# Row sums begun among the first weights, one scale for x, five weights split inside the first layer, and its first two row tiles aggregated together

**Profile.** One profiled execution on the slowest core, in us unless ns is written; L12 is line 12 of the kernel. 1 busy time (PEld: TensorE's weight loads), 2 busy tenths in 40 slices (PEclk: granted clock), 3 DMA queues, 4 the chain that ended last, 5 costly groups with the idle time before them and its releaser, 6 DMA issues.

```text
span 2391.4 us, 33792 instructions
## 1 busy us (share of the span) xinstructions
PE 2272.1 (95%) x12812; PEld 1156.5 (48%) x12812; DVE 1421.7 (59%) x2651; ACT 561.3 (23%) x743; POOL 194.9 (8%) x312
## 2 busy tenths in 40 slices
PE   8475999999999999999999999999999999999997
PEld 4333555554555555555554555555555554444443
DVE  5695555554466667777667466666666667333233
ACT  2594222222122221121124221222222223200000
POOL 0601110111000000000000000000000000011111
PEclk9787999999999999999999999999999999999998
DMA  8394767664044444444446034444444445134332
GB/s 294 141 393 173 249 231 247 237 216 149 1 150 115 123 119 117 119 115 117 116 111 205 1 115 118 117 118 119 118 121 121 121 110 164 50 135 148 138 134 98
DMA packets 121165, 345.72 MB, mean 145 GB/s; under 512 B 22047, under 2 KB 55839, under 8 KB 103171
## 3 DMA queue, kind: packets, MB, share of 16 engines
q1 hardware_dynamic: 106306, 293.46, 38.3%
q0 software_dynamic: 14768, 51.03, 6.2%
HBM read 210.34 MB, written 76.39 MB: 120 GB/s over the span
## 4 chain that ended last, share of the span: by engine, by line
PE 84%; DVE 5%; ACT 3%; issue 2%; POOL 2%; SPq 2%; DMA 1%; DVEq 0%; ACTq 0%; POOLq 0%
PE bank L787 46%; PE bank L727 22%; PE bank L700 7%; PE bank L712 5%; PE bank L748 2%; ACT junk L861 2%; SPq L450 2%; PE bank L645 1%; POOL xn L568 1%; DVE cmax L1244 1%; POOL xt L568 1%; ACT arow L943 0%; DMA v<-in_L_gnn_Wk 0%; DMA columns<-blocks 0%; DVE pT L1184 0%
## 5 line engine op out<-in xcount | busy, mean ns | idle before, releaser
L787 PE MATMUL bank<-v,pT 128*128 128x512 f16 x5376 | 1191.6, 380 | 3.9 <-issue 2.2
L787 PEld LDWEIGHTS bank<-v,pT 128*128 128x128 f16 x5376 | 524.6, 98 | 602.3 <-issue 8.0
L727 PE MATMUL bank<-xT,qT 128*128 128x512 f16 (+1 forms) x3168 | 617.4, 354 | 0.5 <-DVE qT L1221 0.5
L727 PEld LDWEIGHTS bank<-xT,qT 128*128 128x128 f16 x3168 | 293.2, 98 | 312.3 <-DVE qT L1221 1.0
L700 PE MATMUL bank<-w,xT 128*128 128x512 f16 x1056 | 241.1, 389 | 11.8 <-DVE v L1168 10.5
L903 ACT ACTIVATE pT<-columns 128x1408 f16<-128x1408 f32 x80 | 110.2, 1377 | 563.8 <-DMA columns<-blocks 563.8
L943 ACT ACTIVATE arow<-arow,negmax,const 128x2708 f32<-128x2708 f32 x44 | 116.3, 2643 | 371.1 <-DVE negmax L1262 196.4
L1122 DVE STREAM_TRANSPOSE blocks<-arow 128x2688 f32<-128x2688 f32 x40 | 119.1, 2978 | 121.2 <-ACT arow L943 121.2
L1197 DVE SCALAR_TENSOR_TENSOR pT<-bank,ascale,pT 128x512 f16<-128x512 f32 x132 | 89.8, 682 | 151.6 <-ACT pT L925 150.9
L700 PEld LDWEIGHTS bank<-w,xT 128*128 128x128 f16 x1056 | 104.5, 100 | 144.9 <-issue 23.7
L1244 DVE TENSOR_REDUCE cmax<-arow 128x1 f32<-128x512 f32 (+1 forms) x264 | 158.8, 615 | 2.5
(11 more groups left out here) (184 smaller groups left out, 1306.9 us busy)
## 6 DMA issues: line engine op xcount, KB each, us to landing
arow<-in_adj SPq DMA_DIRECT2D x71, 1354.0 KB, 6.7
columns<-blocks SPq DMA_DIRECT2D x640, 88.0 KB, 2.1
turned_adjacency<-pT SPq DMA_DIRECT2D x22, 1376.0 KB, 5.7
pT<-turned_adjacency SPq DMA_DIRECT2D x22, 1376.0 KB, 5.7
x_rows<-xn POOLq DMA_DIRECT2D x66, 256.0 KB, 2.4
x_turned<-xt SPq DMA_DIRECT2D x264, 64.0 KB, 4.6
xr<-x_rows POOLq DMA_DIRECT2D x66, 256.0 KB, 3.1
blocks<-x_turned SPq DMA_DIRECT2D x36, 256.0 KB, 5.2
```

Of the source, the lines that this page charges most:

```text
L727: last = nc.tensor.matmul(b[:, 0:w], qT[:, s, qh, k, :], xT[:, xh, k, 512 * c:512 * c + w], start=(n == 0), stop=(n == 3 * KD - 1))
L787: last = nc.tensor.matmul(out_bank[s][:, :], pT[:, s, ph * TILES + k, :], v16[:, k, vh, :], start=(k == 0 and ph + vh == 0), stop=(k == TI ...
```

**Timings so far.**

- time, median of 3 runs: 2396.46 us (2392.91 to 2397.57)
- the profiled execution: time, span: 2392.99 us, 2391.4 us
- TensorE (PE) busy over the span: 2272.1 us, 95%
- VectorE (DVE) busy: 1421.7 us, 59%
- ScalarE (ACT) busy: 561.3 us, 23%
- GpSimd (POOL) busy: 194.9 us, 8%
- 60 to 80 us: PE busy, granted clock: 0.00 us, 0.54
- 80 to 100 us: 11.24 us, 0.61
- 140 to 160 us: 18.94 us, 1.00
- 160 to 180 us: 3.49 us, 0.68
- 180 to 200 us: 3.67 us, 0.59
- 200 to 220 us: 12.58 us, 0.62
- 220 to 240 us: 19.97 us, 1.00

**Computes.**

```python
def _L0_gnn_ref(x, adj, W, b):
    deg = adj.sum(axis=1)
    dis = (deg + EPS) ** (-0.5)
    a_norm = dis[:, None] * adj * dis[None, :]
    h = a_norm @ x
    return h @ W.T + b

def _L1_gnn_ref(H, A, W_Q, W_K, W_V):
    scores = jnp.einsum('nd,md->nm', H @ W_Q, H @ W_K) * A * scale
    return jax.nn.softmax(scores, axis=1) @ (H @ W_V)

def _L2_gnn_ref(x, spatial_encoding, edge_encoding, Wq, bq, Wk, bk, Wv, bv):
    q = x @ Wq.T + bq
    k = x @ Wk.T + bk
    v = x @ Wv.T + bv
    a = q @ k.T * scale + spatial_encoding + edge_encoding
    return jax.nn.softmax(a, axis=-1) @ v

def _L3_gnn_ref(x, adjacency, node_degree, W, b):
    a_hat = adjacency + jnp.eye(n)
    dinv = jax.lax.rsqrt(node_degree)
    pooled = (dinv * a_hat * dinv) @ x + x
    return jax.nn.relu(pooled @ W + b)

deg = jnp.maximum((adj != 0).astype(jnp.float32).sum(-1), 1.0)
x = _layernorm(x + _L0_gnn_ref(x, adj, ...))
x = _layernorm(x + _L1_gnn_ref(x, adj, ...))
x = _layernorm(x + _L2_gnn_ref(x, adj, adj, ...))
x = _layernorm(x + _L3_gnn_ref(x, adj, deg[..., None], ...))
```

**Patch.** Adjacency tiles are summed in another order, four ahead of the first turning of x and five during it; tiles 0 and 1 stay in the buffer from which they are aggregated. All x tiles share one scale, which ScalarE and VectorE apply as they split a turned tile, and GpSimd no longer touches x. Only V0 is split ahead of the first layer; M1, M2 and V1 to V3 follow as five units, one per three row tiles of the first layer: largest magnitude, maximum across partitions, scale, high half, low half, store. M2 and the turned V2 are parked in DRAM until then. The power for the degrees is taken in two parts (18 and 4 tiles), and the maximum ahead of the aggregation goes through TensorE. Row tiles 0 and 1 are aggregated together, group by group. Turned rows for the second layer come back through 5 buffers and no longer 10.

```diff
-SUM_SLOTS = 6
+SUM_SLOTS = 8
 SQ = 32
 PROJECTED = TILES // 3
-SUMMED_AT = (7, 14)
+SUMMED_AT = {3: 4, 7: 5, 11: 6, 15: 7, 19: 8}
+UNITS = 5
+MOST = 18
...
+        EARLY = [(2, 0), (3, 1), (4, 2), (5, 3), (6, 0), (7, 1), (8, 2), (9, 3), (0, 0), (1, 1)]
+        SUM_ORDER = EARLY + [(t, 4 + (t - 10) % 4) for t in range(10, TILES)]
+        FIRST_FREE = {4: 5, 5: 10, 6: 16, 7: 20}
...
-        WQ1, WK1, WV2T, WK1T, WQ2, WK2, W0, W0T, WV1, WV2, W3 = range(11)
-        M2_SLOT, WQ1T, M1_SLOT = WK1, WQ2, WK2
-        final = [W0T, WV1, WV2T, W3, M1_SLOT, M2_SLOT]
-        SPLIT_ORDER = (M2, M1, V1, V2, V3, V0)
-        split_at = [halves(WK1T), halves(WQ1T), halves(WV2), halves(W0), halves(M2_SLOT),
-                    w16[:, :, :, :].rearrange("p h k n -> p h (k n)")]
+        WQ1, WK1, WV2T, WK1T, WQ2, WK2, W0T = range(7)
+        WV2, W0 = 10, 15
+        M2_SLOT, WQ1T, M1_SLOT = WK1, WQ2, WV2
+        UNIT_SLOT = M1_SLOT
+        UNIT_ORDER = (M1, M2, V1, V2, V3)
+        PARKED = {M2: 0, V2: 1}
+        unit_halves = columns_flat[:, 0:KD * D].bitcast(F16).rearrange("p (h n) -> p h n", h=2)
+        first_halves = w16[:, :, :, :].rearrange("p h k n -> p h (k n)")
...
+        PAIR = [(0, 0), (0, 1), (0, 2), (1, 0), (0, 3), (1, 1), (0, 4), (1, 2), (0, 5), (1, 3), (1, 4), (1, 5)]
...
-            for i, w in ((WK1, wk1), (WQ2, wq2), (WK2, wk2), (WQ1, wq1), (WV2, wv2), (W0, w0), (WV1, wv1), (W3, w3)):
+            def load_weight(i, w):
+
                 sp.dma_start(slot3(i), w.rearrange("(k p) n -> p k n", p=P)).then_inc(w_in[i], 16)
+
+            load_weight(WK1, wk1)
+            load_weight(WQ2, wq2)
+            load_weight(WK2, wk2)
...
+            load_weight(W0, w0)
+            load_weight(WQ1, wq1)
+
+            def first_pass(n):
+
+                t, i = SUM_ORDER[n]
...
+            first_pass(0)
+            first_pass(1)
+            load_weight(WV2, wv2)
+            for i, b in enumerate((b0, bv2, b3)):
+                sp.dma_start(bias[:, i, :], b.partition_broadcast(P)).then_inc(bias_in, 16)
+
+            for n in range(2, TILES):
+                first_pass(n)
+
+            def unit_load(u):
+
+                which = UNIT_ORDER[u]
+                sp.wait_ge(split_lo, u + 1)
+                sp.wait_ge(parked, 16 * len(PARKED))
+                if which in PARKED:
+                    sp.dma_start(slot(UNIT_SLOT), parked_dram[PARKED[which]]).then_inc(unit_in, 16)
+                else:
+                    w = wv1 if which == V1 else w3
+                    sp.dma_start(slot3(UNIT_SLOT), w.rearrange("(k p) n -> p k n", p=P)).then_inc(unit_in, 16)
+
+            def unit_store(u):
+
+                sp.wait_ge(split_lo, u + 2)
+                sp.dma_start(split_dram[STORED[UNIT_ORDER[u]]].rearrange("p (h n) -> p h n", h=2), unit_halves)\
+                    .then_inc(split_stored, 16)
...
-            pool.wait_ge(bounds_set, 1)
-            nc.gpsimd.partition_all_reduce(bound[:, :], amax[:, :], P, RMAX).then_inc(bounds_all, 1)
-
-            for n, which in enumerate(SPLIT_ORDER[:-1]):
-                pool.wait_ge(split_lo, n + 1)
-                pool.dma_start(split_dram[STORED[which]].rearrange("p (h n) -> p h n", h=2), split_at[n]).then_inc(split_stored, 16)
-
-            pool.wait_ge(x_scaled, 1)
-            for t in range(TILES):
-                at_least(pool, x_turned, t - 3)
-                nc.gpsimd.tensor_scalar(x_stage[t % 4], x_first(t), xscale[:, t:t + 1], None, ALU.mult).then_inc(x_staged, 1)
+            pool.wait_ge(job_taken, 8)
+            pool.dma_start(parked_dram[PARKED[M2]], slot(M2_SLOT)).then_inc(parked, 16)
+            pool.wait_ge(early_set, 1)
+            nc.gpsimd.partition_all_reduce(early_bound[:, :], early[:, :], P, RMAX).then_inc(early_all, 1)
+            pool.wait_ge(job_taken, 22)
+            pool.dma_start(parked_dram[PARKED[V2]], slot(WV2T)).then_inc(parked, 16)
...
+            pool.wait_ge(x_turned, TILES)
             pool.wait_ge(pow_wanted, 1)
-            nc.gpsimd.tensor_tensor(dis[:, :], tmp[:, :], mhalf[:, :], ALU.pow).then_inc(pow_done, 1)
-            pool.wait_ge(bounds_set, 2)
-            nc.gpsimd.partition_all_reduce(dbound[:, :], dmax[:, :], P, RMAX).then_inc(bounds_all, 1)
-            pool.wait_ge(x_staged, TILES)
+            nc.gpsimd.tensor_tensor(dis[:, 0:MOST], tmp[:, 0:MOST], mhalf[:, 0:MOST], ALU.pow).then_inc(pow_done, 1)
+            pool.wait_ge(pow_wanted, 2)
+            nc.gpsimd.tensor_tensor(dis[:, MOST:TILES], tmp[:, MOST:TILES], mhalf[:, MOST:TILES], ALU.pow).then_inc(pow_done, 1)
             load_x(0, 0, 0)
             load_x(0, 1, 1)
             for l in LAYERS:
@@ -607,8 +672,13 @@
                         if not is_tail(t):
                             pool.wait_ge(out_taken, l * TILES + t)
                             load_x(l, t + 1, 1 - s)
-
-                over_tiles(pool, body)
+                    if l == 0 and t % 3 == 1 and t < 3 * UNITS:
+                        which = UNIT_ORDER[t // 3]
+                        pool.wait_ge(bounds_set, t // 3 + 1)
+                        nc.gpsimd.partition_all_reduce(bound[:, which:which + 1], amax[:, which:which + 1], P, RMAX)\
+                            .then_inc(bounds_all, 1)
+
+                over_tiles(pool, body, unrolled=l == 0)
...
-            pe.wait_ge(split_lo, len(SPLIT_ORDER))
+            pe.wait_ge(split_lo, 1)
 
             def turn_x(t):
 
                 at_least(pe, x_lo_done, t - 3)
-                pe.wait_ge(x_staged, t + 1)
+                if t < TILES - 2:
+                    pe.wait_ge(x_in[0 if t < 5 else 1 if t < 10 else 2], 16)
+                else:
+                    pe.wait_ge(x_in[len(X_FIRST) + t - (TILES - 2)], 16 if t < TILES - 1 else XR_TAIL)
                 for k in range(KD):
                     last = nc.tensor.transpose(turn_bank[t % 4][:, k * P:(k + 1) * P],
-                                               x_stage[t % 4][:, k * P:(k + 1) * P], ident[:, :])
+                                               x_first(t)[:, k * P:(k + 1) * P], ident[:, :])
...
+                def aggregate_pair():
+
+                    for q, (t, g) in enumerate(PAIR):
+                        pe.wait_ge(group_lo, q + 1)
+                        for k in blocks_of(g):
+                            pe.wait_ge(v_lo, k + 1)
+                            for ph, vh in ((0, 0), (0, 1), (1, 0)) if k < TILES - 1 else ((0, 0),):
+                                last = nc.tensor.matmul(out_bank[t][:, :], pT[:, t, ph * TILES + k, :], v16[:, k, vh, :],
+                                                        start=(k == 0 and ph + vh == 0), stop=(k == TILES - 1))
+                        if g == CHUNKS - 1:
+                            last.then_inc(used, 1)
+                        if q + 4 < len(PAIR):
+                            ahead = PAIR[q + 4]
+                            turn_group(ahead[0], ahead[0], ahead[1])
+                        else:
+                            turn_group(2, 0, q + 4 - len(PAIR))
+                    for g in range(4, CHUNKS):
+                        turn_group(2, 0, g)
...
+                    for t, g in PAIR[0:4]:
+                        turn_group(t, t, g)
+                    pe.wait_ge(dmax_set, 1)
+                    nc.tensor.transpose(bank[4][0:2, 0:P], dmax[:, :], ident[:, :]).then_inc(dmax_turned, 1)
+                    pe.wait_ge(dmax_picked, 1)
+                    nc.tensor.matmul(bank[4][:, P:P + 2], ones[0:2, :], dtop[0:2, 1:3], start=True, stop=True).then_inc(dmax_all, 1)
+                    aggregate_pair()
+                over_tiles(pe, rows, first=0 if l else 2, unrolled=l == 0)
                 if l == 3:
...
+                if o == 0:
+                    act.wait_ge(scales_set, 1)
+                    nc.scalar.activation(first_halves[:, 0, :], slot(W0T), ACT.Copy, scale=early_scale[:, 0:1]).then_inc(split_hi, 1)
+                elif o < 3:
+                    sum_abs(o + 1)
+
+            def unit_hi(u):
+
+                act.wait_ge(scales_set, u + 2)
+                at_least(act, split_stored, 16 * u)
+                which = UNIT_ORDER[u]
+                nc.scalar.activation(unit_halves[:, 0, :], slot(UNIT_SLOT), ACT.Copy, scale=scale[:, which:which + 1])\
+                    .then_inc(split_hi, 1)
...
+            nc.vector.tensor_reduce(early[:, 1:2], xabs[:, :], AX.X, ALU.max)
+            sum_row(0)
+            dve.wait_ge(job_taken, 14)
+            nc.vector.tensor_reduce(early[:, 0:1], slot(W0T), AX.X, ALU.max, apply_absolute_value=True).then_inc(early_set, 1)
+            sum_row(1)
+            centre(WQ1T, KD, 18)
+            dve.wait_ge(early_all, 1)
+            powers(early_bound[:, :], early_scale[:, :], early_inv[:, :], W_TOP)
+            dve.drain().then_inc(scales_set, 1)
+            sum_row(2)
+            dve.wait_ge(split_hi, 1)
```

(174 more changed lines are left out.)

146 lines of the change are left out of this document (65 added, 81 removed).

**Outcome.** New time over old: 0.9775, so faster.

The changed kernel takes 2340.38 us (median of 4 runs, 2338.95 to 2342.36) against 2394.68 us for the kernel before in the same comparison: ratio 0.9775, 95% interval [0.9758, 0.9792], 54.3 us less. The profiled execution took 2340.91 us, its span is 2339.4 us.

The account below looks back on a forecast made before the run. Bound: a serial prologue, not TensorE. Turning from 62 to 100 us, sums to 139, factors to 145, pair to 182: 63 us less, later layers unchanged, so 2334 us predicted, range 2319 to 2352.

Parts of the forecast that it names:

- allowed 38 us for it where 34 were reckoned: Turning of x: 22 tiles with 7 projections cost TensorE 34 us; coupled with five row sums taken as 38.
- the 100 forecast: End of the turning of x: start near 62 us plus 38 us, so at 100 us.
- Turning would start near 62 us and not 88.: After the last weight product: it ends at about 62 us, one split suffices, so turning starts near 62 instead of 88.
- one of the serial steps: Serial prologue before the first aggregation: GpSimd begins to scale x only at 86.25 us, at 1.55 us a tile.
- Nine rows summed early, 13 left, 39 us.: Row sums after the turning: nine rows already summed, 13 left at 2.97 us each, 39 us, to 139 us.
- 6 us from the last sum to the factors, where 22 stood.: After the row sums: no reload of two rows, most power ahead, maximum through TensorE; 6 us for 22, to 145.
- the three terms that the forecast names: Before the first aggregation: 6.99 us DMA wait, 7.6 us last sum and power, 5.67 us idle GpSimd before the maximum.
- The pair takes 37 us.: Row tiles 0 and 1: two tiles of TensorE work plus a start paced by v's splits, about 37 us, to 182.
- The later tiles wait for TensorE, and the five splits fit.: Rest of first layer: later tiles wait for TensorE; the five splits should fit in the other engines' idle time.
- The strongest way to a loss: Five units: GpSimd alternation plus 7 us VectorE/ScalarE work holds up tiles, 90 us lost, about 2424 us; slower: chance 0.03.
- the forecast's 63 us: Total gain forecast once the pair ends at 182 us: 63 us less, with later layers unchanged.

**Why the prediction was right, and what it left out.**

The forecast was 2334 us in a range of 2319 to 2352; 2340.4 us was measured. The main cause of the 54.3 us is that the work between the last weight product and the first aggregation no longer runs in series: the first adjacency group is split 54.1 us earlier (147.08 us and not 201.22). Of these, 20.9 us are gained by the start of the turning of x, 25.8 more by the last row sum, and 7.4 more by the first split. Runs that put a part back isolate 7.2 us (five splits) and 15.5 us (the row sums ahead of the turning); the rest is read from the two traces.

Before, one maximum served all six weight operands and so waited for the last product; six splits, their stores and GpSimd's scaling of x followed, and TensorE stood idle for 30.28 us until the first x tile could be turned. In its chain of waits the maximum and the scales take 6.9 us (57.72 to 64.64), the splits 13.7 (to 78.37), the issue of one store 0.5 and GpSimd's idle start 7.2. Only V0 and x need a scale there; now theirs is ready while the last product runs, TensorE waits 0.7 us after it, and ScalarE and VectorE sum four rows by then.

In part the closeness is luck. The forecast had the turning start 5 us too early, but allowed 38 us for it where 34 were reckoned, and it took 34.1; so the first sum after it began at 101.16 us, near the 100 forecast. And the 12.2 us that it left out (the last point below) were partly made up by 2 to 4 us won behind the first layer (from the spans and from the medians), of which it had none.

- *Turning would start near 62 us and not 88.* It starts at 67.09, so 20.9 us are gained and not 26. The last product was to end at 62 us and ended at 66.4; the forecast laid its delay on two row sums and the maxima of x ahead of its centring. They do end last in the changed kernel, where TensorE waits 2.62 us for the centring. But they are not the only limit: with no sums ahead of the turning, the product still began at 50.56 us (50.97 in the changed kernel), because the turning of the weight Wv2 stands before it in TensorE's order, and Wv2's load is queued behind two adjacency tiles (issued at 24.89 us in the changed kernel, at 4.95 before); TensorE waited 6.57 us for it in that run. The product itself also took 15.45 us and not 13.75: the granted clock, as a share of full speed, was 0.82 between 40 and 60 us (0.97 before), after TensorE had paused for its inputs. With five further splits put back ahead of the turning the kernel took 2347.6 us, 7.2 more, so this part of the gain is the splits' own time on ScalarE and VectorE. In that run they begin while the product still runs, so splits behind it, as before, can cost more. The rest of the idle stretch was waiting for the shared maximum and for GpSimd to start; neither was tried by itself.
- *GpSimd's scaling, 1.55 us a tile, was listed as one of the serial steps.* Its pace was none: with the scaling put back on GpSimd the kernel took 2342.2 us, no measurable difference, since turning goes at about 1.55 us a tile anyway, by the row sums and projections between. Its late start, at 86.25 us, was one by the trace of the kernel before.
- *Nine rows summed early, 13 left, 39 us.* This was right: from the start of the tenth sum at 101.16 to the end of the last at 141.05 us are 39.9. With no sums ahead of the turning and four during it (18 left after it) the kernel took 2355.8 us, 15.5 more. This is the largest part of the change that a run isolates.
- *6 us from the last sum to the factors, where 22 stood.* Right in size: 6.0 us from the end of the last sum to the first split, 13.5 before, the latter with 3.90 us of one power and some 6 us of GpSimd idle ahead of the maximum. The 22 is not the sum of the three terms that the forecast names, which give 20.3; from the start of that DMA wait to the first split the trace has 23.5. And the 6.99 us of DMA were not the reload of the first two tiles: they were the load of the short last tile, issued at 177.03 us and landed at 184.76. It is hidden behind other sums now: VectorE waits 0.83 us there. This part was read from the two traces and not tried by itself.
- *The pair takes 37 us.* It takes 35.8 us (43.7 before). The forecast had the size from the work of two tiles and the splits of v at their start; what makes it shorter than before it did not say, and pairing is not it: with tile 0's store moved ahead of tile 3's load and the two tiles one after the other, the stretch was 37.3 us and the kernel took 2331.7 us, and with the same store and the pair 36.3 us and 2329.9 us, no measurable difference in the time. Most of it is the order of TensorE's instructions: before, it had to turn three groups (the last two of tile 0 and the first of tile 1), and wait for their banks, ahead of tile 0's first matmul. With that order put back the same waits appeared and the stretch was 42.7 us, although only 2 us of that reached the end; the last 1.0 us to 43.7 stays open. The Trainium skill says in "TensorE: Matmul & The Clock Gate", section "The mechanism", that matmuls start and end in program order; the traces agree: before, tile 0's first group was split at 201.97 us, and its first matmul ran at 210.05, behind transposes that waited 2.4 and 2.9 us for banks in between.
- *The later tiles wait for TensorE, and the five splits fit.* The splits do: the end of tile 2 and the last turning of the first layer lie 291.02 us apart in both kernels. The strongest way to a loss, GpSimd switching between maximum and power, happened and cost TensorE nothing: it kept its 16.2 us a tile. But tile 2 itself did not wait for TensorE. Its buffer is tile 0's, and tile 0's store is issued after the load of tile 3, which waits for the last turning of the pair; so the store went out at 175.08 us, landed 11.87 us later, and 12.2 us were lost. With the store ahead of that load the kernel took 2329.9 us, 10.5 less, and tile 2 followed without a gap. That is the term that the sum left out: without it the forecast's 63 us are the 62.1 gained by the end of tile 1.

The change of the whole time is a little larger than the 49.9 us at the first layer's end: 52.0 us between the two spans, 54.3 between the medians. Another 1.4 us are won by the end of the projections ahead of the second layer (45.88 us against 46.78 for their main part), and the rest comes later; why was not followed up.

**What to carry to other kernels.**

Look at which results a stage needs first, and give these their own maximum, scale and split; one reduction for all ties the first user to the last producer. When a stage is moved forward or fused, go through each in-order queue that it touches: a store that frees a buffer, put behind a load that waits for something later, ate a fifth of what the rest had won here (12.2 of 62.1 us). Transposes that wait for a bank, put ahead of matmuls that are ready, stretched two tiles by 5.4 us, though little of that reached the end. Row sums and other work on inputs that are known from the start belong into the waits of the first stage: here they cost 1.1 us of delay, and the kernel without them took 15.5 us more.

**What was not expected of the hardware.**

GpSimd stood idle at changes between the partition maximum and an ordinary operation, in both directions. The timeline of GpSimd in the kernel after (start us, us, ..., idle before):

```profile
130.29 3.27 POOL L663 TENSOR_TENSOR dis<-tmp,mhalf 128x18 f32<-128x18 f32 x1 [78.61 <-DVE tmp L1242]
...
202.02 0.38 POOL L678 PARTITION_ALL_REDUCE bound<-amax  x1 [7.07 <-issue]
210.88 0.59 POOL L652 TENSOR_TENSOR rstd<-vareps,mhalf 128x1 f32<-128x1 f32 x1 [8.48 <-issue]
```

The five returns to the power add up to 46.5 us of idle (8.5 to 9.9 each) in which GpSimd waited for nothing that the profile shows; VectorE waited 19.7 us in all for the results. On the way to the maximum only the first unit shows it; the other four maxima began within 0.2 us of their input, after 7.0 to 8.1 us of idle. Nor does it show where the next operation comes much later: the power at 130.29 us, 84 us after a maximum, began 0.15 us after its input. TensorE kept its 16.2 us a tile. The Trainium skill, "GPSIMD Engine Reference", section "Instruction dispatch", has about 6 us of code load at the first call of a freshly loaded routine, not visible in a profile: the idle ahead of the maximum (7.07 here, 5.67 before) is near it, and the way back is longer than it says. That code is loaded at each of these changes is not shown by any run here.
